# States, first-layer products and router of a fused block, with the first half of the tokens brought forward

## The edit

- VectorE takes the states in two halves: half 0 (tiles 0 and 1) straight after the first carry, with only the carry into tile 2 behind it; the carry into tile 3 and the states of half 1 follow the first half's second norm. The tT_lo of half 0 stands inside the states of half 1.
- TensorE takes the far products by halves: half 0 after the formations of experts 3 to 6, half 1 after the first expert's products over the first half.
- A formation is in two parts, form_whole (w1 into the bank) and form_high (minus w1_hi), with three banks for them instead of two; parts of the first ones go ahead of ScalarE's roundings.
- SPLIT goes from 3 to 4; the logits are taken by halves; the turn of the second half comes after the first-half products of all four experts; route_best stands before the third of the first-half clamps.
- ScalarE's list has w1_high(2) earlier, w1_low(1) later, and the table load ahead of w1_low(7). The load of w2 is issued after the small loads of b2.
- The warm-up products go from (7, 1, 2, 12, 3, 5) to (7, 1, 2, 3, 0, 8).

```diff
@@ -272,14 +272,14 @@
 
         XT, PAU, FOLD, AU, BETA, DCOL, MIXW, ZT = (0, 1), (2, 3), 3, (4, 5), 6, 4, 0, 1
         AHAT, UHAT, Y = (7, 1), 6, (4, 5, 6, 7)
-        LOW = (3, 2)
+        LOW = (3, 2, 0)
         Z1T, MISC, Y2 = (0, 6), 7, (6, 7)
         LAST = (0, 1, 2, 3)
         PENULT = (6, 5)
 
         RING = (2, 3, 4, 5, 0, 1)
-        SPLIT = 3
-        WARM = (7, 1, 2, 12, 3, 5)
+        SPLIT = 4
+        WARM = (7, 1, 2, 3, 0, 8)
 
         ROUTED = 3
         SECONDS = {3: (0,), 4: (1, 2), 5: (3,), 6: (4,), 7: (5,)}
@@ -357,12 +357,12 @@
             for e in range(NE // 2):
                 sp.dma_start(w1_s[:, 2 * e:2 * e + 2, :], w1[:, 2 * e:2 * e + 2, :]).then_inc(w1_in[e], 16)
-            sp.dma_start(w2_s[:], w2).then_inc(w2_in, 16)
             sp.wait_ge(fills, 6)
             for j in range(TT):
                 for n in range(3):
                     sp.dma_start(b2_blocks[(n * TT + j) * NE:(n * TT + j + 1) * NE, tile_cols(j)],
                                  b2).then_inc(b2_in, 16)
+            sp.dma_start(w2_s[:], w2).then_inc(w2_in, 16)
 
@@ -480,25 +480,25 @@
 
             def w1_low(e):
                 act.wait_ge(lo_ready, e + 1)
-                act.activation(w1_lo[:, e, :], bank[:, LOW[e % 2], :], ACT.Identity).then_inc(lo_done, 1)
+                act.activation(w1_lo[:, e, :], bank[:, LOW[e % len(LOW)], :], ACT.Identity).then_inc(lo_done, 1)
 
             w1_high(0)
             w1_high(1)
+            w1_high(2)
             act.wait_ge(nb_done, 1)
             for j in range(TT):
                 act.activation(Z[:, j, :], X[:, j, :], ACT.Identity, bias=nb[:, j:j + 1],
                                scale=rs[:, 0, 0, j:j + 1]).then_inc(r0_done, 1)
             w1_low(0)
-            w1_high(2)
             act.wait_ge(s_done, 1)
             act.activation(near[:].rearrange("p r (c l) -> p r l c", l=L), S[:, 0:2, :, :],
                            ACT.Identity).then_inc(near_done, 1)
-            w1_low(1)
             act.wait_ge(zT_ready, 1)
             act.wait_ge(dcol_done, 1)
             act.activation(skipT[:], bank[:, ZT, :], ACT.Identity, bias=dcol[:, 1:2],
                            scale=dcol[:, 0:1]).then_inc(skip_done, 1)
             w1_high(3)
+            w1_low(1)
             w1_low(2)
             w1_high(4)
             w1_low(3)
@@ -508,8 +508,8 @@
             w1_low(5)
             w1_high(7)
             w1_low(6)
+            act.preload_act_table_set("silu_and_others")
             w1_low(7)
-            act.preload_act_table_set("silu_and_others")
             act.wait_ge(b2_in, 16 * 3 * TT)
             act.activation(b2_parts[:], b2_blocks[:], ACT.Identity).then_inc(b2_round, 1)
 
@@ -706,11 +706,9 @@
                 d *= 2
 
 
-            dve.tensor_copy(carry[quad(1), :], K[quad(0), 0:2, C]).then_inc(carry_done, 1)
-            old = K[quad(0), 0:2, C]
-            for q in (1, 2):
+            def follow(q, old, new):
+
                 end, part_ = ends[:, q - 1, :], after[:, q - 1, :]
-                new = after[:, 0, :] if q == 1 else carry[quad(3), :]
                 dve.wait_ge(ends_done, q)
                 link(dve.scalar_tensor_tensor(part_, old, end[:, 2:3], end[:, 0:2], ALU.mult, ALU.add))
                 dve.scalar_tensor_tensor(new[:, 0:1], old[:, 1:2], end[:, 3:4], part_[:, 0:1],
@@ -718,32 +716,32 @@
                 dve.scalar_tensor_tensor(new[:, 1:2], old[:, 0:1], end[:, 3:4], part_[:, 1:2],
                                          ALU.mult, ALU.add).then_inc(step_done, 1)
                 dve.wait_ge(step_done, 2 * q)
-                old = new
+
+            def states(i):
+
+                p, n = quads(i), PT * NS
+                cre, cim = carry[p, 0:1], carry[p, 1:2]
+                B = K[p, :, 0:C]
+                loose(dve.scalar_tensor_tensor(G[p, 1, :], B[:, 2, :], cim, B[:, 1, :], ALU.mult, ALU.add))
+                loose(dve.scalar_tensor_tensor(G[p, 0, :], B[:, 2, :], cre, B[:, 0, :], ALU.mult, ALU.add))
+                if i == 1:
+                    low_t(0)
+                settle(chain[0] - 1)
+                loose(dve.scalar_tensor_tensor(G[p, 1, :], B[:, 3, :], cre, G[p, 1, :], ALU.mult, ALU.add))
+                settle(chain[0] - 1)
+                loose(dve.scalar_tensor_tensor(G[p, 0, :], B[:, 3, :], cim, G[p, 0, :], ALU.mult, ALU.subtract,
+                                               reverse1=True))
+                settle()
+                for m, plane, g in ((m1, 2, G[p, :, :]), (m2, 3, G[p, ::-1, :])):
+                    dve.tensor_tensor(m[p], S[p, plane:plane + 1, :, :].rearrange("p o l c -> p o c l").to_broadcast([n, 2, C, L]),
+                                      g.rearrange("p r (c o) -> p r c o", o=1).to_broadcast([n, 2, C, L]),
+                                      ALU.mult).then_inc(far_done, 1)
+
+            dve.tensor_copy(carry[quad(1), :], K[quad(0), 0:2, C]).then_inc(carry_done, 1)
             dve.wait_ge(carry_done, 1)
-            dve.wait_ge(third_carry, 1)
-
-
-            cre, cim = carry[:, 0:1], carry[:, 1:2]
-            B = K[:, :, 0:C]
-            loose(dve.scalar_tensor_tensor(G[:, 1, :], B[:, 2, :], cim, B[:, 1, :], ALU.mult, ALU.add))
-            loose(dve.scalar_tensor_tensor(G[:, 0, :], B[:, 2, :], cre, B[:, 0, :], ALU.mult, ALU.add))
-            settle(chain[0] - 1)
-            loose(dve.scalar_tensor_tensor(G[:, 1, :], B[:, 3, :], cre, G[:, 1, :], ALU.mult, ALU.add))
-            settle(chain[0] - 1)
-            loose(dve.scalar_tensor_tensor(G[:, 0, :], B[:, 3, :], cim, G[:, 0, :], ALU.mult, ALU.subtract,
-                                           reverse1=True))
-            settle()
-
-
-            def token_order(plane):
-                return S[:, plane:plane + 1, :, :].rearrange("p o l c -> p o c l").to_broadcast([P, 2, C, L])
-
-            def over_steps(planes):
-                return planes.rearrange("p r (c o) -> p r c o", o=1).to_broadcast([P, 2, C, L])
-
             dve.wait_ge(s_done, 1)
-            dve.tensor_tensor(m1[:], token_order(2), over_steps(G[:]), ALU.mult).then_inc(far_done, 1)
-            dve.tensor_tensor(m2[:], token_order(3), over_steps(G[:, ::-1, :]), ALU.mult).then_inc(far_done, 1)
+            states(0)
+            follow(1, K[quad(0), 0:2, C], after[:, 0, :])
 
 
             def y_stats(i):
@@ -798,8 +796,10 @@
             second_var(0)
             first_sum(0)
             second_norm(0, (0,))
+            follow(2, after[:, 0, :], carry[quad(3), :])
+            dve.wait_ge(third_carry, 1)
+            states(1)
             y_stats(1)
-            low_t(0)
             y_cov(1)
 
             def hid(e, t, ready, h=slice(0, HB)):
@@ -830,7 +830,7 @@
 
 
             def route_best():
-                dve.wait_ge(logit_done, 1)
+                dve.wait_ge(logit_done, PAIRS)
                 link(dve.tensor_tensor(lg[:], bank[:, MISC, 0:TT * NE].rearrange("p (t e) -> p t e", e=NE),
                                        gate_b.rearrange("p (o e) -> p o e", o=1).to_broadcast([P, TT, NE]), ALU.add))
                 for j in range(TT):
@@ -880,8 +880,9 @@
                     add_tile(e, j, y2_tile(e, j))
 
             for e in range(SPLIT):
+                if e == SPLIT - 2:
+                    route_best()
                 hid_half(0, e)
-            route_best()
             for e in range(NE):
                 if e < SPLIT:
                     hid_half(1, e)
@@ -996,24 +997,34 @@
             last.then_inc(dcol_ready, 1)
 
 
-            def form_low(e):
-                to = bank[:, LOW[e % 2], :]
+            def form_whole(e):
+
+                pe.wait_ge(w1_in[e // 2], 16)
+                if e >= len(LOW):
+                    pe.wait_ge(lo_done, e - len(LOW) + 1)
+                pe.matmul(bank[:, LOW[e % len(LOW)], :], ident, w1_s[:, e, :], start=True, stop=False)
+
+            def form_high(e):
+
                 pe.wait_ge(w1_round, e + 1)
-                if e >= 2:
-                    pe.wait_ge(lo_done, e - 1)
-                pe.matmul(to, ident, w1_s[:, e, :], start=True, stop=False)
-                pe.matmul(to, minus[:], w1_hi[:, e, :], start=False, stop=True).then_inc(lo_ready, 1)
-
+                pe.matmul(bank[:, LOW[e % len(LOW)], :], minus[:], w1_hi[:, e, :], start=False,
+                          stop=True).then_inc(lo_ready, 1)
+
+            form_whole(0)
+            form_whole(1)
             keep_warm(WARM[3], AU[1])
             pe.wait_ge(minus_done, 1)
-            form_low(0)
-            form_low(1)
+            pe.wait_ge(mix_done, 2)
+            form_whole(2)
+            form_high(0)
+            form_high(1)
+            form_high(2)
             pe.wait_ge(dcol_done, 1)
             for j in range(TT):
                 pe.wait_ge(r0_done, j + 1)
                 last = pe.transpose(bank[:, ZT, tile_cols(j)], Z[:, j, :], ident)
             last.then_inc(zT_ready, 1)
-            form_low(2)
+            form_whole(3)
```

(80 more changed lines are left out.)

## The computation

```python
z = layernorm(x)                                     # no affine
# L0: state model, 32 states, through an FFT of the gates
a = sigmoid(log_gamma) * tanh(ln(z) @ Wa.T + ba);  u = ln(z) @ WB.T + bB
a_hat = fft(a);  a_hat *= sigmoid(2 * (1 - max(abs(a_hat), 1e-8)))
h_hat = associative_scan(h[t] = a_hat[t] * h[t-1] + fft(u)[t])   # over 512 tokens
y = real(ifft(h_hat)) @ WC.T + bC + D_skip * z
x1 = x + layernorm(y)
# L1: mixture of 8 experts, the best 2 with softmax weights
z1 = layernorm(x1);  t = rmsnorm(z1) * norm_scale
logits = t @ gate_w + gate_b;  w = softmax(top2(logits))
for e in range(8):                                   # hidden width 2 x 256
    h = swiglu(t @ w1[e] + b1[e]);  acc += w[:, e] * (h @ w2[e] + b2[e])
out = x1 + layernorm(z1 + acc)
```

## Where the time went without the edit

| | |
|---|---|
| median of 3 runs | 81.28 us (80.16 to 81.38) |
| the profiled execution | 80.09 us, its span 78.3 us on core 1 |
| spans of the 8 cores | 75.9 to 78.3 us |
| TensorE busy | 69.2 us (88%) |
| VectorE busy | 56.2 us (72%) |
| ScalarE busy | 46.8 us (60%) |
| GpSimd busy | 12.1 us (15%) |
| chain that ended last | TensorE 71%, ScalarE 18%, all others 2% or less each |

### One profiled run, no edit

One profiled execution on the slowest core, in us unless ns is written; L12 is line 12 of the kernel. 1 busy time (PEld: TensorE's weight loads), 2 busy tenths in 40 slices (PEclk: granted clock), 3 DMA queues, 4 the chain that ended last, 5 costly groups with the idle time before them and its releaser, 6 DMA issues.

```text
span 78.3 us, 1387 instructions; the slowest of 8 cores (75.9 to 78.3 us)
## 1 busy us (share of the span) xinstructions
PE 69.2 (88%) x450; PEld 52.4 (67%) x450; DVE 56.2 (72%) x236; ACT 46.8 (60%) x96; POOL 12.1 (15%) x29
## 2 busy tenths in 40 slices
PE   6999999898999993699999999999999999999300
PEld 2286773455634630499999979879889898899200
DVE  0074757999893565480799999999907959799970
ACT  3433779999388069259897994580192854900330
POOL 5153700000100063030242300000000000000340
PEclk9999999999999999956999999999999999999998
DMA  0669899993000000000000000000000000000004
GB/s 0 186 105 234 113 283 306 368 378 107 0 0 0 0 0 0 0 4 0 8 0 0 0 0 0 4 0 8 0 0 0 0 0 0 0 0 0 0 7 128
DMA packets 2454, 4.38 MB, mean 56 GB/s; under 512 B 304, under 2 KB 1680, under 8 KB 2320
## 3 DMA queue, kind: packets, MB, share of 16 engines
q1 hardware_dynamic: 2160, 4.14, 18.9%
q10 hardware_dynamic: 288, 0.17, 0.7%
HBM read 4.05 MB, written 0.26 MB: 55 GB/s over the span
## 4 chain that ended last, share of the span: by engine, by line
PE 71%; ACT 18%; issue 2%; DVE 2%; POOLq 1%; POOL 1%; DVEq 1%; ACTq 0%
PE bank L1086 17%; PE bank L1057 11%; PE bank L1060 11%; PE bank L1058 10%; PE bank L941 6%; PE bank L1004 5%; ACT w_lo L483 3%; PE bank L1023 2%; ACT w_hi L479 2%; ACT Z L489 2%; ACT L512 2%; ACT L455 2%; PE bank L1020 1%; PE bank L947 1%; PE bank L1117 1%
## 5 line engine op out<-in xcount | busy, mean ns | idle before, releaser
L532 ACT ACTIVATE glu<-bank,b1g 128x256 f32<-128x256 f32 (+1 forms) x22 | 11.9, 581 | 11.6 <-PE bank L1060 11.4
L1057 PE MATMUL bank<-tT_hi,w_hi 128*128 128x256 f32 (+1 forms) x44 | 15.9, 361 | 0.6 <-ACT tT_hi L521 0.6
L1060 PE MATMUL bank<-tT_lo,w_hi 128*128 128x256 f32 (+1 forms) x44 | 15.5, 352 | 0.0
L1086 PEld LDWEIGHTS bank<-w_s,lin 128*128 128x128 f32 x128 | 14.9, 192 | 0.8 <-issue 0.4
L1058 PE MATMUL bank<-tT_hi,w_lo 128*128 128x256 f32 (+1 forms) x44 | 15.3, 347 | 0.0
L1086 PE MATMUL bank<-w_s,lin 128*128 128x128 f32 x128 | 15.2, 275 | 0.0
L533 ACT ACTIVATE lin<-bank,b1l 128x256 f32<-128x256 f32 (+1 forms) x22 | 12.0, 580 | 0.6 <-PE bank L1060 0.5
L386 POOL TENSOR_TENSOR rs<-var,half 128x2 f32<-128x2 f32 x8 | 5.7, 712 | 41.3 <-DVE var L917 30.3
L810 DVE SCALAR_TENSOR_TENSOR lin<-glu,lin 128x512 f32<-128x512 f32 (+1 forms) x12 | 10.4, 870 | 0.4
L1057 PEld LDWEIGHTS bank<-tT_hi,w_hi 128*128 128x128 f32 x44 | 9.1, 207 | 1.4 <-ACT tT_hi L521 0.8
L941 PE MATMUL bank<-const-bfloat16-1.0 128*128 128x512 bf16 x30 | 9.2, 447 | 0.8 <-PEq L1170 0.8
(11 more groups left out here) (161 smaller groups left out, 87.1 us busy)
## 6 DMA issues: line engine op xcount, KB each, us to landing
w_s<-in_w SPq DMA_DIRECT2D x4, 512.0 KB, 9.5
w_s<-in_w SPq DMA_DIRECT2D x1, 1024.0 KB, 11.3
third_s<-in_third SPq DMA_DIRECT2D x1, 348.0 KB, 3.8
X<-in_x SPq DMA_DIRECT2D x2, 128.0 KB, 2.9
b_blocks<-in_b SPq DMA_DIRECT2D x12, 4.0 KB
second_s<-in_second SPq DMA_DIRECT2D x1, 128.0 KB, 2.7
out<-fin SPq DMA_DIRECT2D x1, 128.0 KB, 1.9
first_s<-in_first ACTq DMA_DIRECT2D x1, 99.0 KB, 2.8
```

What stands on the lines that cost most here:

```text
L532: return act.activation(dst, src, ACT.Silu, bias=b1g[:, e, h:h + 1], scale=ALPHA)
L1057: pe.matmul(dst, w1_hi[:, e, c], tT_hi[:, t], start=True, stop=False)
L1060: return pe.matmul(dst, w1_hi[:, e, c], tT_lo[:, t], start=False, stop=True)
L1086: last = pe.matmul(to, lin[:, e, h, tile_cols(j)], w2_s[:, e, h * D:(h + 1) * D], start=(h == 0), stop=(h == HB - 1))
```

## Measured

Run time went up by 1.4%.

The changed kernel takes 81.78 us in the median of 20 runs, the kernel before 80.75 us in as many beside it. The ratio is 1.0144, with a 95% interval of 1.0107 to 1.0181. The change makes the kernel 1.4% slower.

A forecast was written before the change was run, and what follows sets the result against it. The path ran through first-half states, norms and router's weights, then equal TensorE-bound work; of 3 us gained at the first expert, VectorE's list left 1 us. Forecast 80.4 us, range 79.0 to 82.0.

The forecast's parts named there:

- First expert 3 us earlier: TensorE's first expert product starts at about 29.3 us instead of 32.35, 3 us earlier.
- The two savings: Ahead of the first expert: half a set of far products ends 1.3 us earlier; a further 1.6 us wait is removed.
- Most of it lost in VectorE's list: VectorE's second carries and states, 2.3 us, plus one 1.07 us clamp precede the router's weights, ready at 45.7 us.
- The second carries and states: On VectorE ahead of the router's weights, the second half's carries and states take 2.3 us.
- The list behind tT_hi: VectorE's work up to the router's weights: same as before, 7.4 us from tT_lo's end, plus one clamp.
- TensorE's pause: TensorE, with four experts by halves, reaches the router's weights at 42.9 us and stands about 2.8 us.
- 1 us gained of the 3: TensorE goes on from the router's weights at 45.7 us instead of 46.7; equal, TensorE-bound work follows.
- The clock: TensorE's granted clock, called the uncertain part: a shorter pause may spare some 1.6 us; a new one may lower it.
- The old fall of the clock: Granted 0.79 on average from 32.3 to 40.3 us, costing some 1.6 us; perhaps spared, but VectorE's list would hide it.
- the strongest way to the slow side: The new 2.8 us stand brings a clock fall behind it on bare TensorE work: 82.0 us.
- the likeliest case: Whole kernel at 80.4 us; within 2% of before given chance 0.62.

## Afterwards

### Why the prediction was wrong

The main cause of the outcome: the change lengthens VectorE's way from the first expert's start to the router's weights by nearly as much as it brings that start forward. The start comes 2.9 us earlier (8.82 us after the end of the scan instead of 11.72). But the second half of the tokens, which now has its own pass of states on VectorE, its own far products and a later turn on TensorE, reaches VectorE's tT_hi (the rounded columns of that half) 7.49 us behind that start instead of 4.95. Another 1.06 us goes to the clamp of a fourth expert (VectorE's pass over the hidden layer of one expert and half of the tokens), which now stands ahead of the weights. Of these 3.6 us, 0.9 fall into the time by which the weights used to be ready ahead of their turn. By the other 2.7 us TensorE takes the weights later (16.95 us behind the first expert's start, 14.28 before); it is there at 14.7 us and stands for 2.3. With VectorE's order of before, the far products in one piece and the turn of the second half two experts earlier, and all else of the change kept, the kernel took 77.44 us (80.7 for the kernel before beside it), where the changed one takes 81.78 and the one before 80.75. What makes it slower and not level is, by the traces, the granted clock, which falls to 0.50 behind the pause on three of eight cores and costs them 1.2 to 1.4 us; the times of the runs with that pause filled are too spread to show it by themselves.

- **First expert 3 us earlier: right.** From the scan's end it is 8.82 us instead of 11.72. The far products went earlier, and ScalarE's table load and bias rounding were over before the second norm. The two savings, 1.3 and 1.6 us, give 29.45 us when taken from 32.35, and not the 29.3 that I wrote; the measured start, put on that core's clock, is 29.44.
- **Most of it lost in VectorE's list: right in kind, too small in size.** I had the weights 16.4 us after the first expert's start (45.7 less 29.3); they were ready at 16.89. The term that was mis-sized is the second half's far products: I took half of the products as half of the time, and 16 of them took 1.16 and 1.22 us, where 32 had taken 1.17 before. So that half's tT_hi was finished at 7.97 us and not at 7.4. The second carries and states took 2.7 us of VectorE and not 2.3, but lay behind the first expert's products. The list behind tT_hi was right: 9.40 us, of which 1.06 is the added clamp.
- **TensorE's pause: right in kind.** I had 2.8 us; it is 2.3. TensorE came to the weights 14.7 us after the first expert's start, where I had 13.6; half of that miss is the same far products.
- **"1 us gained of the 3": the step that failed in the sum.** I had TensorE go on 25.1 us after the scan, against 26.1 on the one core of before that I had read. The changed kernel needs 25.67 to 26.02 us, as the weights come 0.5 us and the first expert 0.15 us later than reckoned. The six cores of before that had lost time to the clock in between needed 25.9 to 26.2 us, so they gain some 0.3 us; the two that had not needed 24.8 and 24.9 us, so they lose 0.9. I had read one core and taken it for all eight. On the median core nothing is left (52.25 us from the scan to TensorE's end, 52.16 before), and against the two cores of before that lost no clock (50.8 and 50.9 us) the five of the changed kernel that lost none are 1.1 to 1.5 us longer (51.97 to 52.30). Besides, I had reckoned from 81.28 us, the median of three runs of the kernel before; over 20 runs it is 80.75.
- **The clock: the step that turned the sign.** The old fall of the clock, in the first half's experts, went as I had said it might: the granted clock is 1.00 in the 8 us behind the first expert's start on all eight cores, where it was 0.79 or 0.80 on six cores before, and VectorE's list hid the gain. I gave a fall behind the new pause as the strongest way to the slow side, at 82.0 us, and then left it out of the likeliest case. It happened: three of eight cores in the profile take 27.5 to 27.7 us behind the weights where five take 26.3. The time is that of the slowest of eight cores, and over 14 runs about half of the cores had the lower mean clock; in 12 of the 14 the slowest core was one of them. An event that hits half of the cores belongs to the likeliest case. With ten idle products in that pause, all eight cores took 26.3 us.
- **A stretch that I did not price.** The change runs the first formations where 12 warm-up products had been. Where the expert weights land late, TensorE stands idle there and then forms at half the clock. With the later pause filled alone, two of eight cores stood for 2.1 and 3.0 us and started their far products 4.9 and 6.1 us after the scan, the others at 3.0 to 3.3. With both stretches filled none did, and the slowest core needed 52.70 us from the scan to TensorE's end. In the profile of the changed kernel itself no core was hit; how often its other runs were is not known.

Two rivals fell. That the place of the weights in VectorE's list was at fault: with two clamps moved behind them they came 2.1 us earlier, TensorE then waited 2.1 us for the opening of the sums, and the time was no better (82.73 us beside 80.7 for before). That one moved part was at fault by itself: with the turn of the second half moved forward by one expert alone the ratio stayed at 1.0146, with the states made whole alone it was 1.0119. The second half reached VectorE's tT_hi 7.01 and 6.87 us after the first expert in these two, 7.49 in the changed kernel, and 3.40 with the states whole and the turn two experts earlier. VectorE's second pass of states and TensorE's late turn cover each other. How much of the 4.3 us belongs to the place of route_best (the choice of the best two experts), which went with them, was not tried apart.

The Trainium skill, TensorEngine Tiling, Key Properties, says that tiles of the array work independently and can load weights and multiply in parallel. By that rule products on four groups of 32 partitions hide each other, and on two groups they hide half as much. The trace agrees: 32 products over four groups took 1.17 us before, 16 over two groups 1.16 and 1.22, and 16 over four groups, the near ones, 0.73:

```profile
21.48 0.73 PE L1034 MATMUL bank<-mix,near 32*128 32x128 f32 x16
```

### What to carry to other kernels

Before bringing half of the work forward, price the halves: an operation over 64 partitions may take as long as over 128, on VectorE and in TensorE's small products alike, so the same list then holds it twice, and the half that was left behind pays. Look for the next event at which both halves meet (here the router's weights), add up each engine's list to it, and compare the later of the two with the later one before: what one engine gains only up to there turns into a pause. And where the time is that of the slowest of several cores, a pause on TensorE that brings the clock down on some of them belongs in the likeliest case.

### What the runs showed of the hardware

Half of the partitions saved nothing on VectorE. The two planes of far states took 1.12 us for one half and 1.13 us for the other over 64 partitions each in the changed kernel. Over 128 partitions, before, both took the same 1.12 us: they started 0.52 us apart, and the second took 0.60. The Trainium skill, VectorE: DVE Perf Modes, in the section on why tensor_reduce can't reduce along the partition axis, has each of the 128 partition lanes as an independent pipeline, along which the free dimension streams; the trace agrees, as 256 elements a lane cost the same in both.

Pauses of nearly one length end differently from core to core. In the changed kernel TensorE stood 2.3 us on core 0 and on core 1 alike; core 0's clock stayed at 1.00, core 1's fell to 0.50. In the kernel before, the 8 us behind the first expert's start had a granted clock of 0.79 or 0.80 on six of eight cores and 1.00 on two. So one core's trace is not enough to say whether a pause costs anything.
